# The last steps of a cross attention: own buffers and banks, a carried maximum, two subtractions on GpSimd

**Profiler page.** The page is one execution under the profiler, slowest core; times in us unless marked ns, Lnnn a source line. Parts: engine busy times, 40 slices in busy tenths (PEclk is TensorE's granted clock), DMA queues, the critical chain, the costliest instruction groups (busy, mean ns, idle before and its releaser), DMA issues.

```text
span 351.4 us, 5254 instructions
## 1 busy us (share of the span) xinstructions
PE 329.5 (94%) x2018; PEld 276.8 (79%) x2018; DVE 265.7 (76%) x408; ACT 202.8 (58%) x288; POOL 15.0 (4%) x42
## 2 busy tenths in 40 slices
PE   6999999999998998989998897989899999999995
PEld 5678778777876776668876696788799999999993
DVE  2799744663554456876689989768999999999984
ACT  4626625042454436650467687466587887878861
POOL 1200000000010000012000200200000000000000
PEclk9999999999999999999999999999999999999999
DMA  6997301200022200233784679264599999999300
GB/s 200 415 373 253 119 2 30 120 2 1 2 71 57 83 2 0 92 121 101 308 296 140 207 274 392 100 248 164 194 359 329 364 337 335 353 322 337 117 2 30
DMA packets 17768, 63.71 MB, mean 181 GB/s; under 512 B 2352, under 2 KB 2480, under 8 KB 15824
## 3 DMA queue, kind: packets, MB, share of 16 engines
q1 hardware_dynamic: 17056, 61.02, 49.4%
q0 software_dynamic: 688, 2.36, 2.4%
HBM read 63.11 MB, written 0.26 MB: 180 GB/s over the span
## 4 chain that ended last, share of the span: by engine, by line
PE 65%; DVE 20%; ACT 5%; DMA 4%; issue 3%; SPq 1%; POOL 0%; POOLq 0%; DVEq 0%; ACTq 0%
PE proj L1147 10%; PE proj L1149 10%; PE proj L1148 9%; PE pvp L1577 6%; DVE hl L697 6%; PE sps L1269 3%; PE pvp L1291 3%; PE tps L1279 3%; PE pvp L1581 3%; PE sps L1147 3%; PE sps L1148 3%; PE sps L1149 3%; ACT hl L403 2%; DMA raw<-in_wv 2%; DMA raw<-in_wqu 2%
## 5 line engine op out<-in xcount | busy, mean ns | idle before, releaser
L403 ACT ACTIVATE hl<-raw 128x2048 fp32r<-128x2048 f32 (+3 forms) x39 | 55.8, 1431 | 22.0 <-PE proj L1149 10.4
L403 ACT ACTIVATE hl<-area 128x1408 fp32r<-128x1408 f32 (+1 forms) x39 | 54.0, 1416 | 4.4 <-PE tps L1149 4.4
L1147 PE MATMUL proj<-hl 128*128 128x512 f32 x128 | 52.4, 409 | 2.8 <-DVE hl L766 2.0
L1149 PE MATMUL proj<-hl 128*128 128x512 f32 x128 | 50.1, 391 | 0.0
L1148 PE MATMUL proj<-hl 128*128 128x512 f32 x128 | 49.9, 390 | 0.0
L1036 DVE TENSOR_TENSOR hl<-area,hl 128x1408 fp32r<-128x1408 f32 x26 | 42.1, 1618 | 1.2 <-ACT hl L403 1.1
L697 DVE TENSOR_TENSOR hl<-raw,hl 128x2048 fp32r<-128x2048 f32 (+1 forms) x19 | 40.2, 2117 | 3.3 <-ACT hl L403 3.3
L1147 PEld LDWEIGHTS proj<-hl 128*128 128x128 f32 x128 | 24.0, 188 | 10.5 <-DVE hl L766 2.4
L1577 PE MATMUL pvp<-hl,cTh 128*128 128x512 f32 x102 | 26.5, 395 | 2.6 <-DVE hl L1042 2.6
L1149 PEld LDWEIGHTS proj<-hl 128*128 128x128 f32 x128 | 24.0, 188 | 5.4
L1148 PEld LDWEIGHTS proj<-hl 128*128 128x128 f32 x128 | 24.1, 188 | 4.2
(11 more groups left out here) (258 smaller groups left out, 687.1 us busy)
## 6 DMA issues: line engine op xcount, KB each, us to landing
area<-in_w1r SPq DMA_DIRECT2D x12, 704.0 KB, 7.3
area<-in_w3r SPq DMA_DIRECT2D x12, 704.0 KB, 9.7
area<-in_w2r SPq DMA_DIRECT2D x12, 512.0 KB, 5.0
raw<-in_wom SPq DMA_DIRECT2D x4, 1024.0 KB, 4.8
raw<-in_ctx SPq DMA_DIRECT2D x3, 1024.0 KB, 12.6
raw<-in_wqu SPq DMA_DIRECT2D x4, 768.0 KB, 4.4
raw<-in_w1r SPq DMA_DIRECT2D x4, 704.0 KB, 7.1
raw<-in_w3r SPq DMA_DIRECT2D x4, 704.0 KB, 9.0
```

Of the source, the lines that this page charges most:

```text
L403: return nc.scalar.activation(o, i, ACT.Copy)
L1147: nc.tensor.matmul(o, w[0], m[0], start=start, stop=False)
L1149: return nc.tensor.matmul(o, w[0], m[1], start=False, stop=stop)
```

**Timings so far.**

| what | before |
|---|---|
| time, median of 3 runs | 353.21 us (353.1 to 353.44) |
| time of the profiled execution | 353.23 us |
| its span in the trace | 351.4 us |
| PE (TensorE) busy | 329.5 us, 94% |
| DVE (VectorE) busy | 265.7 us, 76% |
| ACT (ScalarE) busy | 202.8 us, 58% |
| POOL (GpSimd) busy | 15.0 us, 4% |
| chain that ended last | PE 65%, DVE 20%, ACT 5%, DMA 4%, issue 3% |

**Reference program.**

```python
q = w8a8_linear(x, wq, bq)                      # dynamic int8 quantisation
k = cond @ wk.T + bk
v = cond @ wv.T + bv
scores = einsum('bhnd,bhld->bhnl', q, k) / sqrt(32) + mask
attn = softmax(scores, axis=-1)
o = einsum('bhnl,bhld->bhnd', attn, v)
x = x + w8a8_linear(o, wo, bo)                  # needs the row maximum of |o|
x = x + mla(layernorm(x))                       # Wkd, Wkr, Wqr, ... in float32
x = x + experts(layernorm(x))
```

**Change tried.**

- Blocks 12 to 15 get other places in SBUF; 12 and 13 use the space of keys that are no longer read.
- The transposes of blocks 11, 13 and 15 go to the two banks `proj`, so that they need not wait for the copies of the block before.
- The second half's reduction starts from the first half's result and gives the maximum of both; the joint maximum is gone, and an exponential waits for its own block alone.
- The low halves of the weights 7 and 8 are made by GpSimd, not VectorE.
- On TensorE the scores of group 7's second half go ahead of the transposes of block 13, and the row of scales goes to the scores' bank, behind the transposes of block 14. ScalarE makes the high half of weight 7 ahead of its copy of block 10.

```diff
-        sbuf = area[:, 13312:16384].rearrange("p (r k) -> p r k", r=3)
+        slot_at = [13312 + KEYS * (w % 3) for w in range(12)] + [0, KEYS, 13312 + KEYS, 13312 + 2 * KEYS]
+        pbuf = [area[:, c:c + KEYS] for c in slot_at]
+        last_user = [None] * 3 + list(range(9)) + [None, None, 10, 11]
...
+        def tbank(w):
+            return proj if w >= 11 and w % 2 else tps
...
+        LO_POOL = (7, 8)
+
         def split_at(q):
-            return lo_done, q + 1
+            if q in LO_POOL:
+                return lo_pool, LO_POOL.index(q) + 1
+            return lo_done, q + 1 - sum(p < q for p in LO_POOL)
...
+            for q in LO_POOL:
+                gp.wait_ge(hi_done, q + 1)
+                if q > LO_POOL[0]:
+                    gp.wait_ge(lo_pool, q - LO_POOL[0])
+                nc.gpsimd.tensor_tensor(where[q][1][:, :], raw[:, q % RAW, :], where[q][0][:, :], ALU.subtract).then_inc(lo_pool, 1)
+            gp.wait_ge(lo_pool, 2)
...
             def exp_pair(w):
-                act.wait_ge(nm_ready, w // 2 + 1)
-                s = sbuf[:, w % 3, :]
+                act.wait_ge(s_red, 4 * (w // 2) + 3 + w % 2)
+                s = pbuf[w]
...
+            hi(7)
             pt_evac(10)
-            hi(7)
             pt_evac(11)
...
+                if c:
+                    v.wait_ge(s_red, 4 * i + 2)
                 for h2 in range(2):
                     w = 2 * i + h2
-                    if w >= 3 and c == 0:
-                        v.wait_ge(t_mm, 2 * (w - 2))
-                    m = 16 + 4 * (i % 4) + 2 * c + h2
-                    nc.vector.tensor_tensor_reduce(sbuf[:, w % 3, CH * c:CH * (c + 1)], sps[:, CH * h2:CH * (h2 + 1)],
-                                                   mask[:, CH * c:CH * (c + 1)], -1.0, 3e38, ALU.add, ALU.min,
-                                                   accum_out=nmax[:, m:m + 1]).then_inc(s_red, 1)
-
-            def joint_max(i):
-
-                v.wait_ge(s_red, 4 * (i + 1))
-                m = 16 + 4 * (i % 4)
-                nc.vector.tensor_tensor(nmax[:, 2 * i:2 * i + 2], nmax[:, m:m + 2], nmax[:, m + 2:m + 4], ALU.min).then_inc(nm_ready, 1)
+                    if c == 0 and last_user[w] is not None:
+                        v.wait_ge(t_mm, 2 * (last_user[w] + 1))
+                    first, both = nmax[:, 16 + w:17 + w], nmax[:, w:w + 1]
+                    nc.vector.tensor_tensor_reduce(pbuf[w][:, CH * c:CH * (c + 1)], sps[:, CH * h2:CH * (h2 + 1)],
+                                                   mask[:, CH * c:CH * (c + 1)], -1.0, first if c else 3e38, ALU.add, ALU.min,
+                                                   accum_out=both if c else first).then_inc(s_red, 1)
...
             reduce_half(6, 1)
-            joint_max(6)
-            lo(7)
 
             reduce_half(7, 0)
             pt_evac(12)
+            reduce_half(7, 1)
             pt_evac(13)
-            reduce_half(7, 1)
-            joint_max(7)
-            lo(8)
             pt_evac(14)
...
-                nc.tensor.matmul((misc, proj[0])[n][:, :], ones[:, :], dg[:, :, :].rearrange("p t n -> p (t n)"), start=True, stop=True).then_inc(sw_mm, 1)
+                nc.tensor.matmul((misc[:, :], sps[:, 0:512])[n], ones[:, :], dg[:, :, :].rearrange("p t n -> p (t n)"), start=True, stop=True).then_inc(sw_mm, 1)
...
                     if w:
-                        pe.wait_ge((pt_a, pt_d)[c], w)
+                        pe.wait_ge((pt_a, pt_d)[c], w - 1 if w >= 11 else w)
...
             scores(7, 0)
             p_transposes(12)
             back(5)
+            scores(7, 1)
             p_transposes(13)
-            scores(7, 1)
             values(6)
-            row_of_scales(1)
             p_transposes(14)
             back(6)
+            pe.wait_ge(s_red, 32)
+            row_of_scales(1)
             p_transposes(15)
             values(7)
```

More of the change, by code:

```diff
@@ L164, in build @@
         raw_in = [sem(f"raw_in{i}") for i in range(RAW)]
-        hi_done, lo_done = sem("hi_done"), sem("lo_done")
+        hi_done, lo_done, lo_pool = sem("hi_done"), sem("lo_done"), sem("lo_by_pool")
         x_second, x_bias, bk_in, qrn_r, ropeq_step, f_lo13h = sem("x_second"), sem("x_bias"), sem("bk_in"), sem("qrn_ready"), sem("rope_q_step"), sem("f_lo13_half")
@@ L256, in item @@
                 if q >= RAW:
-                    sp.wait_ge(lo_done, q - RAW + 1)
+                    sp.wait_ge(*split_at(q - RAW))
                 sp.dma_start(raw[:, q % RAW, 0:stream[q][1]], stream[q][0]).then_inc(raw_in[q % RAW], 16)
@@ L479, in pt_evac @@
                     act.wait_ge(pv_mm, w // 2)
-                copy(ptbuf[w % 2][:, 0:512], tps[0][:, :]).then_inc(pt_a, 1)
+                copy(ptbuf[w % 2][:, 0:512], tbank(w)[0][:, :]).then_inc(pt_a, 1)
             def ot_evac(i):
@@ L754, in take_row @@
                 v.wait_ge(sw_mm, n + 1)
-                nc.vector.tensor_copy(swrow[:, :], proj[0][:, :]).then_inc(sw_row, 1)
+                nc.vector.tensor_copy(swrow[:, :], sps[:, 0:512]).then_inc(sw_row, 1)
             def dequantise(n):
@@ L840, in pt_evac @@
                     v.wait_ge(pv_mm, w // 2)
-                nc.vector.tensor_copy(ptbuf[w % 2][:, 512:1024], tps[1][:, :]).then_inc(pt_d, 1)
+                nc.vector.tensor_copy(ptbuf[w % 2][:, 512:1024], tbank(w)[1][:, :]).then_inc(pt_d, 1)
             def attend_out(b, j0, j1):
@@ L860, in _ @@
             reduce_half(0, 1)
-            joint_max(0)
             v_evac(19)
@@ L867, in _ @@
             reduce_half(1, 1)
-            joint_max(1)
             pt_evac(1)
@@ L875, in _ @@
             reduce_half(2, 1)
-            joint_max(2)
             pt_evac(3)
@@ L883, in _ @@
             reduce_half(3, 1)
-            joint_max(3)
             pt_evac(5)
@@ L895, in _ @@
             reduce_half(4, 1)
-            joint_max(4)
             pt_evac(7)
@@ L904, in _ @@
             reduce_half(5, 1)
-            joint_max(5)
             pt_evac(9)
@@ L1276, in p_transposes @@
                     if w:
-                        pe.wait_ge((pt_a, pt_d)[c], w)
+                        pe.wait_ge((pt_a, pt_d)[c], w - 1 if w >= 11 else w)
                     for t in range(4):
-                        last = nc.tensor.transpose(tps[c][:, P * t:P * (t + 1)],
-                                                   sbuf[:, w % 3, CH * c + P * t:CH * c + P * (t + 1)], ident[:, :])
+                        last = nc.tensor.transpose(tbank(w)[c][:, P * t:P * (t + 1)],
+                                                   pbuf[w][:, CH * c + P * t:CH * c + P * (t + 1)], ident[:, :])
                     last.then_inc(t_mm, 1)
```

**After the run.** The edit hardly moved the run time (-0.49%).

The changed kernel took 351.87 us (median of 6, 351.67 to 352.26), the kernel before, with its runs beside them, 353.38 us (353.1 to 354.57): a ratio of 0.9951, 95% interval 0.9936 to 0.9965, so about 1.7 us less by the ratio and 1.5 by the medians. The profiled execution took 351.67 us, with a span of 349.7 us instead of 351.4.

The account below looks back on a forecast made before the run. After 133 us waits alternating between engines bound the kernel, then TensorE from the last exponentials. The last values product comes 1.9 us earlier, nearly all reaching the end: 351.4 us, 8 in 10 within 350.6 to 352.5.

Parts of the forecast that it names:

- From the second scores of group 6 to the last exponentials: Last two head pairs: second scores start about 138.2 us instead of 139.42, last exponentials about 146 instead of 149.09.
- No gain up to 133 us: Projections up to 133 us: TensorE works almost without a gap, so removing eight joint maxima there should be worth nothing.
- The lead is not kept whole: After the last exponentials: of some 3 us lead, 1.9 remains at the last values product, 152.2 instead of 154.14.
- The row of scales, ahead of the last transposes: On TensorE before the last transposes: earlier hidden behind the exponentials, now exposed, at an estimated 0.5 us.
- VectorE's subtractions: Group 7: without VectorE's 2.29 us subtraction, reductions wait for values product and scores, starting near 142.3 instead of about 144.07.
- The forecast's way to the slower side: GpSimd's two subtractions stretch VectorE's reductions and copies by a third over eight microseconds: 354.0 us; chance of slower 0.05.

**Why the prediction was right, and which terms were off.**

**The main cause.** The change saves 1.5 us by the medians and 1.7 by the ratio because the transposes of every second block have banks of their own and no longer wait for the copies of the block before. With separate banks for blocks 11, 13 and 15 and the row of scales moved out of those banks, but nothing else, the kernel before fell from 353.43 to 351.41 us (ratio 0.9942, interval 0.9928 to 0.9956): as much as the whole change, 353.38 to 351.87 us (0.9951, 0.9936 to 0.9965). With the old banks put back in the changed kernel, about half the gain was lost: from the first scores of group 6 to the copy of the last values product it needed 20.19 us, against 19.34 with the change and 20.98 before. The half that was lost is block 11's wait: the second scores of group 6 began at 139.27 instead of 138.15. At block 15 the changed kernel had nothing to lose, because it had spent that part on the row of scales: from the transposes of block 14 to those of block 15 it takes 1.90 us, as long as before (1.87), and with the banks alone 0.99.

**From the second scores of group 6 to the last exponentials: right.** The prediction put the second scores of group 6 at 138.2 us (138.15 measured), the reductions behind them at 139.3 (139.21), the first exponential at 139.95 (140.00), the reductions of group 7 at 142.3 (142.30) and the last exponentials at about 146 (145.75).

**No gain up to 133 us: right.** The first scores of group 6 start at 135.14 us instead of 135.16, though the exponentials ahead of it are released earlier. TensorE was busy for 8.00 of the 8 us up to 133 in both kernels, so the joint maxima were off its path.

**The lead is not kept whole: right, but one term was mis-sized, one missing, and the sum is in part luck.** The prediction put the last values product at 152.2 us; it came at 152.47. The row of scales, ahead of the last transposes, was put at 0.5 us; it takes 0.86, and the kernel before already showed 1.12 for it, hidden behind the exponentials. Moved behind the last transposes, into TensorE's wait for the last copies, it left the whole 0.86 us (351.00 us). The other term was not seen: the prediction had TensorE as the limit from the last exponentials on, but the values product of group 6 waits until 146.81 for VectorE's copy of block 13, which the new order puts behind the last reductions. With the old order of scores and transposes on TensorE, and of copy and reductions on VectorE, that product started at 145.84 and the same part of the kernel shrank by 1.00 us (350.88 us). So the new order and the new place of the row cost 1.00 and 0.86 us. That the sum still came within 0.3 us is in part luck. Of the 6.2 us between the last exponentials (146) and the last values product (152.2) the prediction named about 3.5: a values product of 1.97, eight transposes of about 1 and the row at 0.5. It left 2.7 us unnamed. In the trace those three took 3.85 of 6.72 us, and the other 2.87 are the wait ahead of the values product (1.06), a single transpose (0.11) and the transposes of block 15 with their copies (1.70). What it left unnamed was large enough to cover a wait that it had not seen.

**VectorE's subtractions: overrated as a cause.** The prediction had the reductions of group 7 come earlier because VectorE loses its subtraction of 2.29 us. That step is worth only 0.44 us in the changed kernel: with both subtractions back on VectorE it took 352.05 us, and the reductions started at 142.74 instead of 142.30, because TensorE was not ready before that anyway, and the second subtraction fitted into VectorE's 3.13 us of idle time.

**The forecast's way to the slower side: not in this kernel, but not far.** It was that GpSimd's subtractions stretch VectorE's reductions and copies by a third. They did not: copies take 0.69 us under the subtraction as without it. But with the subtractions on GpSimd and the joint maxima kept, the kernel before took 358.34 us, 4.9 us more: the joint maximum, two inputs in SBUF, took 2.09 and 2.72 us instead of 0.16 and ended within 0.02 us of GpSimd's subtraction. The change has no such instruction on VectorE there, since the second reduction carries the maximum of the first on. So the carried maximum removes the one instruction that waited, and the move to GpSimd did no harm with it (352.05 us with the subtractions on VectorE, 351.87 with them on GpSimd). In the Trainium skill, "SBUF — State Buffer", section "Who interferes with whom", says that a VectorE instruction with two SBUF inputs contends with a GpSimd instruction that reads SBUF, by an exclusive lock, and that one with at most one SBUF input, outside the modes that use two ports, does not; the trace agrees, with 2.09 and 2.72 us for the first kind and 0.69 for reductions and copies of the second. The Trainium skill's "GPSIMD Engine Reference", section "Engine selection", puts two-input elementwise work on GpSimd at about twice VectorE's time; the trace agrees, 4.58 against 2.29 us.

**The end.** The shift of 1.67 us at the last values product reached the end whole: the span is 1.7 us shorter.

What stays open: the parts do not add up one by one. Undone in the changed kernel, the banks returned 0.85 us and the subtractions 0.44, while the banks alone gave the kernel before 2.31 in the same part. For the banks the traces show why: the new order and the row of scales stand where blocks 13 and 15 would wait. What the carried maximum, the other places in SBUF and the earlier high half of weight 7 save alone was not run. Nor was the changed kernel with both the old order and the row behind the last transposes. With the old order, TensorE still idles 0.66 us ahead of the values product of group 6, until ScalarE's copy that stands behind the high half of weight 8; moving that half was not run either.

**What to carry to other kernels.**

Where engines hand a buffer back and forth, look for the copy that the next block's producer waits for: here two banks that lay idle were worth 2.31 us to the kernel before, while taking 4.6 us of subtractions off the engine that copies was worth 0.44 to the changed kernel. An instruction put ahead of another to be early is only worth it if someone waits for its result; ask as well what now stands behind it (here a copy that TensorE waited for, at a cost of 1.00 us). Before work goes to GpSimd, list VectorE's instructions with two inputs in SBUF that can run beside it: here even one of 128 x 2 elements waited for the end of GpSimd's instruction, and the kernel lost 4.9 us.

**What was not expected of the hardware.**

- With the subtractions on GpSimd and the joint maxima kept, a VectorE instruction of 0.16 us waited 1.9 and 2.6 us for GpSimd's subtraction to end (2.09 and 2.72 us in the trace), and TensorE, busy for 0.74 of the 3 us ahead, then came back at a granted clock of 0.58 and 0.56, with which the further 0.84 us of the 5.08 us go that this part of the kernel grew by.
- The granted clock of TensorE between 9 and 12 us was 0.53 in the changed kernel's trace (close to the lower level, 1.2 GHz) and 1.00 before, though the change touches no work up to there and TensorE had been busy alike from 6 to 9 us (1.06 and 1.01 us). It cost nothing there: at the first scores of group 6 the two traces are 0.02 us apart. In the kernel before with separate banks alone a longer such stretch did cost: 13 products from 7.85 us on took 0.62 to 0.80 us each where the kernel before has 0.39 to 0.50, the trace counts 14 of them instead of 25 between 7.8 and 13.7 us, and it was 0.92 us late at 32 us and 0.94 at the first scores of group 6. Its granted clock reads 1.00 there all the same. That the two groups of its run times (three near 350.9 us, three at 351.8 to 352.1) come from this is not shown.
- A reduction that starts from a value in SBUF takes 0.74 to 0.75 us, one that starts from a constant 0.69 us.
